# First layer's experts: three rounded products in place of one float32 product, on a deeper pipeline

## What was changed

In the first layer alone, every weight, every tile's transposed input and its transposed hidden values are cut into a rounded value (type float32r) and the rest, also rounded. Each product is then the sum of three rounded ones: high by high, high by low, low by high. Gate and up are one product of 352 columns. The weights are cut in the routing stage beside the shared expert's groups 5 and 6 (ScalarE rounds, VectorE subtracts), into room that the normalized rows and their transposes have left. The loop is one step deeper: in step t TensorE transposes tile t+3, projects t+2, transposes the hidden values of t+1 and multiplies t by the down weights, and the transposes have two banks each. The expert's number is read once for the projection and once for the down product. The copy of the finished rows moves from VectorE to ScalarE.

```diff
@@ -843,10 +843,11 @@
 SETS = 4
 ST = TILES // SETS
 SGR = GROUPS // SETS
+SPLIT_AT = 5
 
 
 def route_stage(nc, X, XN, HTA, WT, EXP_OF, ROW_OF, SHARED, w_router, gate_bias, w_sgate,
-                w_sdown, consts, weight_loads, w_load, xs, hs):
+                w_sdown, consts, weight_loads, w_load, xs, hs, parts):
 
 
 
@@ -934,6 +935,8 @@
         hid_full = sem("hid_full")
         sg_ready = sem("sg_ready")
         hs_ready = sem("hs_ready")
+        split_high = sem("split_high")
+        split_low = sem("split_low")
         V = nc.vector
 
 
@@ -945,6 +948,18 @@
         if hs:
             plan += [("Y", g, c) for g in range(SETS - 1, GROUPS) for c in range(GT)]
         seat = {name: u for u, name in enumerate(plan)}
+
+        def split_units(g, m):
+            n = 3 if m < NS - 1 else 2
+            at = (g - SPLIT_AT) * 2 * EXPERTS // 2 + 3 * m
+            return range(at, at + n) if SPLIT_AT <= g < SPLIT_AT + 2 else ()
+
+        def part(u):
+            WU, WUH, WUL, WD, WDH, WDL, HP = parts
+            e = u % EXPERTS
+            if u < EXPERTS:
+                return WU[:, e, :, :], WUH[:, e, :, :], WUL[:, e, :, :]
+            return WD[0:HP, e, :, :], WDH[0:HP, e, :, :], WDL[0:HP, e, :, :]
 
         def over_e(t):
             return t.unsqueeze(2).to_broadcast(te)
@@ -1155,6 +1170,11 @@
                     v.wait_ge(sg_ready, g * NS + m + 1)
                     V.tensor_tensor(HS[0:HSC[m], m, :], SG[m % 2][0:HSC[m], :],
                                     PY[m % 2][0:HSC[m], :], ALU.mult).then_inc(hs_ready, 1)
+                    for u in split_units(g, m):
+                        v.wait_ge(split_high, u + 1)
+                        raw, high, low = part(u)
+                        V.tensor_tensor(low, raw, high.bitcast(F32), ALU.subtract
+                                        ).then_inc(split_low, 1)
                 for c in range(0, GT, 2):
                     v.wait_ge(pp_full, seat["Y", g, c] + 1)
                     V.tensor_copy(SHARED[:, g, c, :], PP[0][:, 0:D]).then_inc(pp_read[0], 1)
@@ -1202,6 +1222,7 @@
             if hs:
                 for g in range(SETS - 1, GROUPS):
                     gated(g)
+                v.wait_ge(split_low, 2 * EXPERTS)
 
         @block.scalar
         def _(a):
@@ -1238,6 +1259,14 @@
                     a.wait_ge(hs_ready, g * NS + max(0, m - 1))
                     A.activation(SG[m % 2][0:HSC[m], :], PGT[m % 2][0:HSC[m], :], ACT.Silu
                                  ).then_inc(sg_ready, 1)
+                    for u in split_units(g, m):
+                        if u == 0:
+                            for n in range(SETS):
+                                a.wait_ge(scattered[n], 16 * ST * TOPK)
+                            a.wait_ge(w_load, 32 * EXPERTS)
+                            a.wait_ge(hid_full, SPLIT_AT * NS)
+                        raw, high, low = part(u)
+                        A.activation(high, raw, ACT.Copy).then_inc(split_high, 1)
                 for c in range(1, GT, 2):
                     a.wait_ge(pp_full, seat["Y", g, c] + 1)
                     A.activation(SHARED[:, g, c, :], PP[1][:, 0:D], ACT.Copy
@@ -1347,6 +1376,220 @@
             if hs:
                 for g in range(SETS - 1, GROUPS):
                     share(g)
+
+
+def split_expert_stage(nc, EXP_OF, ROW_OF, WUH, WUL, WDH, WDL, xs, ys, ident_d, hid):
...
+        @block.scalar
+        def _(a):
+            A = nc.scalar
+
+            def silu(t, m):
+                a.wait_ge(gu_full, t + 1)
+                if not isinstance(t, int) or t >= 2:
+                    a.wait_ge(hh_ready, t - 1)
+                A.activation(SG[m][:, :], PGU[m][:, 0:hid], ACT.Silu).then_inc(sg_ready, 1)
+
+            def high(t, m):
+                a.wait_ge(ht_full, t + 1)
+                if not isinstance(t, int) or t >= 2:
+                    a.wait_ge(y_full, t - 1)
+                A.activation(HTH[m][0:HP, :, :].rearrange("p c t -> p (c t)"),
+                             PH[m][0:HP, 0:HC * P], ACT.Copy).then_inc(ht_high, 1)
+
+            def rows_out(i, n):
+                t = i * AHEAD + n
+                a.wait_ge(y_full, t + 1)
+                a.wait_ge(stored[n], i * 16)
+                A.activation(YO[n][:, :], PY[n % 2][:, 0:D], ACT.Copy).then_inc(y_read, 1)
+
+            silu(0, 0)
+            silu(1, 1)
+            high(0, 0)
+            with a.Fori(0, ROUNDS) as i:
+                for n in range(AHEAD):
+                    t = i * AHEAD + n
+                    silu(t + 2, n % 2)
+                    high(t + 1, 1 - n % 2)
+                    rows_out(i, n)
+
+        @block.vector
+        def _(v):
+            V = nc.vector
+
+            def turned(t, m):
+                v.wait_ge(xt_full, t + 1)
+                if not isinstance(t, int) or t >= 2:
+                    v.wait_ge(gu_full, t - 1)
+                px = PX[m][:, 0:D]
+                hi = XTH[m][:, :, :].rearrange("p k t -> p (k t)")
+                V.tensor_copy(hi, px).then_inc(xt_high, 1)
+                v.wait_ge(xt_high, t + 1)
+                V.tensor_tensor(XTL[m][:, :, :].rearrange("p k t -> p (k t)"), px,
+                                hi.bitcast(F32), ALU.subtract).then_inc(xt_read, 1)
+
+            def hidden(t, m):
+                v.wait_ge(sg_ready, t + 1)
+                if not isinstance(t, int) or t >= 2:
+                    v.wait_ge(ht_full, t - 1)
+                V.tensor_tensor(HH[m][:, :], SG[m][:, :], PGU[m][:, hid:2 * hid], ALU.mult
+                                ).then_inc(hh_ready, 1)
+
+            def low(t, m):
+                v.wait_ge(ht_high, t + 1)
+                V.tensor_tensor(HTL[m][0:HP, :, :].rearrange("p c t -> p (c t)"),
+                                PH[m][0:HP, 0:HC * P],
+                                HTH[m][0:HP, :, :].rearrange("p c t -> p (c t)").bitcast(F32),
+                                ALU.subtract).then_inc(ht_read, 1)
+            turned(0, 0)
+            turned(1, 1)
+            hidden(0, 0)
+            turned(2, 0)
+            hidden(1, 1)
+            low(0, 0)
+            with v.Fori(0, ROUNDS) as i:
+                for n in range(AHEAD):
+                    t = i * AHEAD + n
+                    turned(t + 3, 1 - n % 2)
+                    hidden(t + 2, n % 2)
+                    low(t + 1, 1 - n % 2)
+
+        @block.tensor
+        def _(pe):
+            T = nc.tensor
+
+            def turn(t, m, n, loads):
+                pe.wait_ge(x_load[n], loads * 16)
+                if not isinstance(t, int) or t >= 2:
+                    pe.wait_ge(xt_read, t - 1)
+                for k in range(KD):
+                    ins = T.transpose(PX[m][:, k * P:(k + 1) * P],
+                                      XG[n][:, k * P:(k + 1) * P], IDENT[:, :])
+                ins.then_inc(xt_full, 1)
+
+            def project(t, m):
+                at = slice(t, t + 1) if isinstance(t, int) else bass.ds(t, 1)
+                e = pe.value_load(EXP_OF[0:1, at], min_val=0, max_val=EXPERTS - 1)
+                pe.wait_ge(xt_read, t + 1)
+                if not isinstance(t, int) or t >= 2:
+                    pe.wait_ge(hh_ready, t - 1)
+                for k in range(KD):
+                    for x, w in ((XTH, WUH), (XTH, WUL), (XTL, WUH)):
+                        ins = T.matmul(PGU[m][:, 0:2 * hid], x[m][:, k, :], w[:, e, k, :],
+                                       start=(k == 0 and w is WUH and x is XTH),
+                                       stop=(k == KD - 1 and x is XTL))
+                ins.then_inc(gu_full, 1)
+
+            def turn_hidden(t, m):
+                pe.wait_ge(hh_ready, t + 1)
+                if not isinstance(t, int) or t >= 2:
+                    pe.wait_ge(ht_read, t - 1)
+                for c in range(HC):
+                    ins = T.transpose(PH[m][0:HP, c * P:(c + 1) * P],
+                                      HH[m][:, c * HP:(c + 1) * HP], IDENT[:, :])
+                ins.then_inc(ht_full, 1)
+
+            def down(i, n):
+                t = i * AHEAD + n
+                m = n % 2
+                e = pe.value_load(EXP_OF[0:1, bass.ds(t, 1)], min_val=0, max_val=EXPERTS - 1)
+                pe.wait_ge(ht_read, t + 1)
+                pe.wait_ge(y_read, i * AHEAD + max(0, n - 1))
+                for c in range(HC):
+                    for h, w in ((HTH, WDH), (HTH, WDL), (HTL, WDH)):
+                        ins = T.matmul(PY[m][:, 0:D], h[m][0:HP, c, :], w[0:HP, e, c, :],
+                                       start=(c == 0 and w is WDH and h is HTH),
+                                       stop=(c == HC - 1 and h is HTL))
+                ins.then_inc(y_full, 1)
+
+            pe.wait_ge(c_load, 16)
+            turn(0, 0, 0, 1)
+            turn(1, 1, 1, 1)
+            project(0, 0)
+            turn(2, 0, 2, 1)
+            project(1, 1)
+            turn_hidden(0, 0)
+            with pe.Fori(0, ROUNDS) as i:
```

(129 more changed lines are left out.)

## The computation

```python
for e in range(N_EXPERTS):
    we = jnp.sum(jnp.where(topk_idx == e, w, 0.0), axis=-1)
    gu = xf @ up_w[e].T
    g_e, u_e = jnp.split(gu, 2, axis=-1)
    h = jax.nn.silu(g_e) * u_e
    out = out + h @ down_w[e].T * we[:, None]
return (shared + out).reshape(B, T, C)
```

## Baseline

| what | before |
|---|---|
| time, median of 3 runs | 2902.87 us (2902.73 to 2904.5) |
| profiled execution: time / span | 2900.36 us / 2898.6 us |
| granted clock, mean over the span (share of full) | 0.914 |
| TensorE busy, 1050 to 1150 us (expert stage) | 92.45 of 100 us, clock 1.00 |
| VectorE / ScalarE / GpSimd busy, same stretch | 36.87 / 19.75 / 38.87 us |
| first and last tile's work on TensorE in this stage | about 1005 and 1223 us |

### One profiled run, no edit

How to read it: one execution, slowest core, us unless ns; L and a number is a source line. 1 busy time by engine, 2 the same in 40 slices (tenths; PEclk the granted TensorE clock), 3 DMA queues, 4 the chain that set the end, 5 groups by cost and what they waited for, 6 DMA issues and landing times. The chain is left out here.

```text
span 2898.6 us, 43136 instructions
## 1 busy us (share of the span) xinstructions
PE 2452.1 (85%) x13864; PEld 1462.2 (50%) x13889; DVE 1503.9 (52%) x3315; ACT 1160.7 (40%) x2406; POOL 764.6 (26%) x976
## 2 busy tenths in 40 slices
PE   7999999999798899803999999999996619999980
PEld 4676566655665577703543343433432615666650
DVE  4544354444443133374779989899841422222227
ACT  3333333333231111122458878888785201111112
POOL 2333233322426033313430030020303361121112
PEclk9999999999869999956999999999998559999995
DMA  3000000000033022233722231222100631111115
GB/s 123 1 0 0 0 0 0 0 0 0 27 110 102 16 86 87 88 117 100 152 89 36 34 45 25 45 38 32 24 2 4 239 105 44 47 44 45 45 44 174
DMA packets 94802, 157.06 MB, mean 54 GB/s; under 512 B 16728, under 2 KB 66232, under 8 KB 94264
## 3 DMA queue, kind: packets, MB, share of 16 engines
q1 hardware_dynamic: 81624, 119.76, 16.3%
q0 software_dynamic: 13056, 35.73, 3.2%
HBM read 98.49 MB, written 63.27 MB: 56 GB/s over the span
## 5 line engine op out<-in xcount | busy, mean ns | idle before, releaser
L2061 DVE TENSOR_REDUCE at_M<-at_MRING 128x1 f32<-128x512 f32 x1024 | 637.0, 685 | 103.3 <-PE at_MRING L2271 99.6
L2178 ACT ACTIVATE at_PB<-at_RING 128x512 f32<-128x512 f32 x1024 | 555.0, 597 | 100.9 <-PE at_RING L2283 74.4
L2299 PE MATMUL at_PO<-at_PB,at_VS 128*17 128x256 f32 x4096 | 321.7, 386 | 10.9 <-ACT at_OS L2185 10.9
L2283 PE MATMUL at_RING<-at_QS,at_KS 49*128 49x512 f32 x1024 | 276.7, 499 | 6.5 <-DMA at_QS<-shift_rows 6.5
L1430 ACT ACTIVATE ex_SG<-ex_PGA 128x176 f32<-128x176 f32 (+1 forms) x146 | 66.8, 457 | 529.5 <-PE ex_PGA L1480 529.5
L1453 DVE TENSOR_TENSOR ex_HH<-ex_SG,ex_PUP 128x176 f32<-128x176 f32 (+1 forms) x146 | 74.9, 513 | 364.8 <-PE ex_PUP L1480 364.8
L2271 PE MATMUL at_MRING<-at_KS,at_QS 48*128 48x512 f32 x1024 | 228.3, 413 | 22.1 <-DMA at_KS<-qk_rows 19.8
L1480 PE MATMUL ex_PGA<-moe_WU,ex_XT 128*128 x584 | 203.9, 472 | 17.8 <-issue 9.9
L2283 PEld LDWEIGHTS at_RING<-at_QS,at_KS 49*128 49x128 f32 x1024 | 111.1, 184 | 206.5 <-ACT at_PB L2178 163.2
L1520 PE MATMUL ex_PY<-moe_WD,ex_HT 128*128 (+1 forms) x864 | 211.2, 380 | 0.0
L1480 PE MATMUL ex_PUP<-moe_WU,ex_XT 128*128 x584 | 195.2, 457 | 0.0
(11 more groups left out here) (265 smaller groups left out, 4042.7 us busy)
## 6 DMA issues: line engine op xcount, KB each, us to landing
ex_XG<-routed_rows SPq DMA_DIRECT2D x160, 128.5 KB, 2.1
cb_GY<-expert_rows SPq DMA_DIRECT2D x32, 512.0 KB, 5.2
at_QS<-qk_rows SPq DMA_DIRECT2D x96, 128.0 KB, 4.7
at_KS<-qk_rows SPq DMA_DIRECT2D x96, 128.0 KB, 7.5
qk_rows<-at_HI SPq DMA_DIRECT2D x16, 512.0 KB
qk_rows<-at_LO SPq DMA_DIRECT2D x16, 512.0 KB
moe_WU<-in_up SPq DMA_DIRECT2D x8, 1024.0 KB
routed_rows<-in_spare SPq DMA_DIRECT2D x2, 2056.0 KB, 14.7
```

What stands on the lines that cost most here:

```text
L2061: V.tensor_reduce(M2[q % 2][:, e, pair, qt, half:half + 1], MRING[u % NM][:, :], AX.X, ALU.max).then_inc(m_read, 1)
L2178: A.activation(PB[(2 * p + e) % PBUF][:, :], take("S", p, e)[:, :], ACT.Exp, scale=SCALE).then_inc(ring_read, 1)
L2283: T.matmul(put("S", p, e)[:, :], KS[rows, 2 * quad + pair, kt * P:(kt + 1) * P], QS[rows, 2 * quad + pair, g * GROUP:(g + 1) * GROUP], sta ...
L2299: ins = T.matmul(PO[32 * j:32 * j + VW, cols], VS[b][:, kt, head * VW:(head + 1) * VW], PB[(4 * step + j) % PBUF][:, cols], start=(kt == 0 ...
```

## On the chip

The kernel needs nearly the same time, 0.35% more.

The changed kernel takes 2906.45 us (median of 20 runs, 2896.0 to 2914.59), the kernel before 2895.92 us (20 runs, 2882.49 to 2906.11). The ratio is 1.0035, with a 95% interval of 1.0019 to 1.005: slower by a third of a per cent, some 10 us. The profiled execution has a span of 2912.5 us against 2898.6.

The account below looks back on a forecast made before the run. TensorE was taken to set the pace: 1.99 us of work, 0.52 of reads and 0.06 of addresses give 2.57 a tile, gaining 20 us over 72 tiles; less 2 for splits and 2 for pipeline start, 2887 us, range 2856 to 2902.

Parts of the forecast that it names:

- The expert number is now read twice a tile, 2 x 0.26: Expert tiles, TensorE: each read of the expert's number costs 0.26 us of issue, so two reads cost 0.52 a tile.
- Six passes of 352 columns, 0.90: Gate and up products: six rounded passes at 0.15 us each take 0.90 us a tile instead of 1.29.
- six of 256, 0.65: Down product: six rounded passes at 0.11 us each take 0.65 us a tile instead of 0.85.
- 1.99: TensorE's work in one expert tile: all rounded passes plus 0.44 us for the transposes, 1.99 us together.
- The 0.06 that was added for addresses: Expert tiles, TensorE: twelve passes with an address worked out at run time add 0.06 us a tile.
- 2.85 us a tile: First layer's 72 expert tiles before the change: one tile takes 2.85 us from one gate product to the next.
- The cutting of the weights, charged with 2 us: Routing stage, VectorE: three weight splits take about 2.4 us, nearly fit gaps of 2.75, and are charged 2 us.
- The way to the other side that was named: Expert tiles: issuing passes sets their rate, 0.19 us each; a tile needs 3.24, ending near 2934 us; slower had chance 0.12.

## Review

### Why the prediction was wrong

It forecast 2887 us, in a range of 2856 to 2902, and gave 0.80 to faster; the measured median is 2906.45 us, 1.0035 of the kernel before (1.0019 to 1.005).

The main cause of the loss: in the changed expert stage TensorE's instruction queue sets the pace, not its passes. The queue works through reads, address arithmetic, waits and matrix instructions one after the other. Each read of the expert's number holds it for 0.65 to 0.87 us, and the change makes two reads a tile where there was one (and one more in every round of eight). Added up from step to step, the reads held the queue for 0.84 us a tile before and 1.54 after, the address steps for 0.76 and 0.97. That is 0.91 us more. Before, the queue stood still for 0.74 us a tile, and now it does not; what goes beyond that is the loss, 0.16 us a tile over 72 tiles. With the second read gone in three quarters of the tiles and all else kept, the kernel took 2870.29 us, 0.9911 of the kernel before, and a tile 2.606 us on average in place of 3.152. With all reads and nearly all address steps gone a tile took 2.122 us, TensorE busy without a gap.

Point by point:

- "The expert number is now read twice a tile, 2 x 0.26" was the step that failed. 0.26 us was what the one read had left idle on TensorE in the kernel before. That is not the price of a read: most of it lay behind the down product's passes, which TensorE was still working through. With three quarters of a read a tile less, a tile was 0.546 us shorter, which is 0.73 for each read, three times the price that was put on it. Its place does not matter on average: moved from in front of the projection to where the second one had stood, the remaining read gave the same time (2.600 and 2.606 us a tile). A gap at a place shows where the queue comes late, not what made it late. The sum also added the reads to the passes, where the longer of two rows counts: 3.15 us of queue beside 2.12 of passes.
- The slack was overlooked. Before, the queue stood still for 0.74 us a tile on average, until ScalarE had copied the hidden values. The deeper pipeline did remove that wait, and it pays without the rounded products: with float32 products, gate and up in one, and both reads it took 2874.74 us, 0.9938 of the kernel before. The new reads and address steps then took more than the room that this left.
- "Six passes of 352 columns, 0.90" and "six of 256, 0.65" were nearly right: 0.16 and 0.12 us a pass. With the transposes that is 2.12 us as measured without reads, where 1.99 had been counted. The 0.06 that was added for addresses came from no row and was far too small: eight address steps hold the queue for 0.97 us a tile. The gain was real and was hidden: with two reads the rounded products were 0.52 us a tile slower than the float32 ones in the same pipeline, for they bring four more address steps, 0.46 us, to a queue that was already full.
- "2.85 us a tile" left out the first tile of each round, 4.0 us with the branch and an extra read. The mean before is 2.995. The branch stays in the changed loop, but the extra read goes, at 0.75 us for a read in the kernel before and nine rounds some 7 us by estimate. This error went the other way.
- The cutting of the weights, charged with 2 us, cost none: the shared expert's groups kept their 17.16 us.
- The way to the other side that was named, issue setting the rate and 2934 us, had the right direction and the right resource. It put the price on the passes, 0.19 each, where it lay on the reads and the address steps.

The Trainium skill, Perfetto Trace Analysis, section "Tensor Engine Instruction (MATMUL, LD_WEIGHTS)", says that the sequencer is free for the next instruction once it has pushed one into the wait queue. The trace agrees: in the changed kernel the down product's read starts at 1102.7 us, when three of the projection's six passes have not begun. The same page of the Trainium skill, section "Sequencer-only Instruction (DRAIN, etc)", says that the profile shows only the execution of such a step, neither its wait nor the push after it. The trace agrees here as well: steps of 18 to 51 ns follow each other by about 0.1 us, so the sum of their lengths understates what the queue spends.

What stays open: a third read added 0.545 us a tile, less than the 0.66 that it holds the queue, because the load in front of the projection became shorter, 298 ns in the median in place of 419. Why that load is longer in the changed kernel is not known.

### What to carry to other kernels

An engine's instruction queue is a resource with a time of its own: lay its steps out over one loop turn, start to start, and compare the sum with the engine's work before making that work shorter but more finely cut. Price a step of the queue by the time that it holds the queue, not by the gap that follows it, and keep a value that was read once in its register until its last use. When a pipeline gets deeper and no engine is named any more as what ended a wait, look at "issue" first.

### What was not expected of the hardware

- One read of a table into TensorE's registers holds its queue for 0.65 to 0.87 us in the changed kernel: a load of 0.30 us (0.42 in the median in front of the projection), 0.15 of arithmetic, an assert step, about 0.06 behind each of them, and in some places an address step of 0.1 ahead. That is about as much as six rounded passes of 256 columns, 0.70.
- Rounded products of three parts took TensorE 2.12 us a tile, with the transposes, where the float32 products need some 2.5, about a seventh less. With two reads in the tile they were slower by 0.52 us.
